# Batches sorted by adapter, each group's pair of adapters copied from a DRAM scratch

### What is the reference?

```python
def cond(x, A, B, ids):                                # x (128, 32, 512), A (8, 512, 16), B (8, 16, 512)
    Bx = einsum('bni,bri->bnr', x, B[ids])
    return einsum('bnr,bor->bno', Bx, A[ids])
def ffn(x, gate_w, gate_s, up_w, up_s, down_w, down_s):  # D_FF = 1376
    gate = x @ (gate_w * gate_s).T
    up = x @ (up_w * up_s).T
    return (silu(gate) * up) @ (down_w * down_s).T
out = x + ffn(cond(x, L0_cond_A, L0_cond_B, itok_B_3_7), ...)
```

### What does the change do?

The batches are sorted by adapter id (group 0 stays as it is). The split AG is stored, adapter by adapter, to a DRAM scratch, and for every group from 1 on the rows of its first and its last adapter are copied from there into one of two buffers; group 1's copy is made in three parts as the stages finish. B is kept with its high and low parts next to each other, and the pair's columns are copied likewise. The four-slot table, the selections that filled its slot 0, the twelve fills of the other slots, and GpSimd's masking of w by slot are gone. A group with ids beyond its first and last takes four passes over the AG of all adapters. The masked u is split in a high and a low part, and the spread is two fp32r products on 64 rows in place of one fp32 product. The scales are broadcast by three DMAs; rows of ids are widened with bf16 products instead of fp32; the warm-up products are 3, 5 and 2 at three places instead of 6 at one.

```diff
-WARMUP = 6
-FIRST_COPY = 3
+WARMUP = (3, 5, 2)
-SR = HALVES * R
-UW = 2 * SR
+AR = 2 * R
+UW = PAIR * AR
...
         @block.sync
-            sp.dma_start(scale_row, s_gu).then_inc(scales_in, 16)
+            def load_scales(n):
+                at, width = 2 * CHUNKS[n][0], 2 * CHUNKS[n][1]
+                sp.dma_start(scales[:, at:at + width], s_gu[:, at:at + width].to_broadcast([P, width])).then_inc(scales_in[n], 16)
...
-            def fill_slots():
-                ...
+            def store_ag(n):
+                sp.wait_ge(ag_hi_ready, n + 1)
+                sp.wait_ge(ag_lo_ready, n + 1)
+                for part, ag_part in enumerate((ag_hi, ag_lo)):
+                    sp.dma_start(ag_split[:, part, :, ag_columns(n)], ag_part[:, ag_columns(n)].bitcast(F32)).then_inc(ag_stored[n // 2], 16)
+
+            def first_ag(n):
+                f0, width = CHUNKS[n]
+                sp.wait_ge(ag_stored[n], 64)
+                for place, a in enumerate(first_pair):
+                    for w_part in range(2):
+                        dst = ag_cur[1][pair_rows(w_part, place), :].bitcast(F32).rearrange("p (k f) -> p k f", k=2)[:, :, f0:f0 + width]
+                        src = ag_split[bass.ds(a, 1)].rearrange("a q r (k f) -> (a q r) k f", k=2)[:, :, f0:f0 + width]
+                        sp.dma_start(dst, src).then_inc(first_ag_in[n], 16)
+
+            load_scales(0)
+            sp.wait_ge(b_in, 16)
+            load_scales(1)
             sp.wait_ge(order_ready, 1)
             sp.wait_ge(raw_cast[0], 1)
             load_x(1)
+            load_scales(2)
...
+            store_ag(0)
+            store_ag(1)
             sp.wait_ge(a_split, 1)
             sp.wait_ge(b_split, 1)
-            sp.wait_ge(w_in[3], 16)
             load_x(2)
-            sp.wait_ge(ag_scaled, 2 * NC)
-            load_x(3)
-            fill_slots()
-            load_x(4)
-            load_x(5)
+            first_ag(0)
+            store_ag(2)
+            store_ag(3)
+            first_ag(1)
+            store_ag(4)
+            store_ag(5)
+            first_ag(2)
+            for g in range(3, X_RING):
+                load_x(g)
...
         @block.gpsimd
-            pool.wait_ge(rows_in, 16)
+            pool.wait_ge(a_in, 16)
             for n in range(1, 2 * NC):
                 pool.dma_start(gt(n), w_gu[:, w_offset(n):w_offset(n) + DC * w_width(n)]).then_inc(w_in[n], 16)
...
             def copy_ag(g):
-                slot = slot_of(pool, copied_slots[1], g)
+                pair = adapters_of(pool, adapters["adapter_of_ag"], g)
                 pool.wait_ge(gu_ready, (g - 1) * NS)
...
-                pool.dma_start(ag_cur[g % 2][:, :].bitcast(F32), ag_all[:, bass.ds(slot * AGW, AGW)].bitcast(F32))\
-                    .then_inc(ag_in[g % 2], 16)
+                for place, a in enumerate(pair):
+                    for w_part in range(2):
+                        pool.dma_start(ag_cur[g % 2][pair_rows(w_part, place), :].bitcast(F32),
+                                       ag_split[bass.ds(a, 1)].rearrange("a q r f -> (a q r) f")).then_inc(ag_in[g % 2], 16)
...
         @block.scalar
+            def um_high(g):
+                act.wait_ge(um_ready, g + 1)
+                reached(act, gu_ready, (g - 1) * NS)
+                copy(um_hi[:, g % 2, :], um[:, :]).then_inc(um_hi_ready, 1)
...
                     take_gate(g, c)
-                    if c == 2 and g + 1 < NG:
+                    if c == 3 and g + 1 < NG:
                         w_high(g + 1)
-                    if c == 3 and g + 2 < NG:
+                    split_high(g, c)
+                    if c == 1 and g + 1 < NG:
+                        um_high(g + 1)
+                    if c == 1 and g + 2 < NG:
                         x_high(g + 2)
-                    split_high(g, c)
...
         @block.vector
+            def um_low(g):
+                dve.wait_ge(um_hi_ready, g + 1)
+                nc.vector.tensor_tensor(um_lo[:, g % 2, :], um[:, :], um_hi[:, g % 2, :], ALU.subtract).then_inc(um_split, 1)
...
         @block.tensor
-            def spread_u(g, route):
...
-                with pe.If(route[1] == 0):
-                    nc.tensor.matmul(w_ps, ks[0:UW, 0:P], um[0:UW, :], start=True, stop=True).then_inc(w_ready, 1)
-                with pe.Else():
-                    nc.tensor.matmul(w_ps, ks[:, P:2 * P], um[:, :], start=True, stop=True).then_inc(w_ready, 1)
+            def spread_u(g):
...
+                pe.wait_ge(um_split, g + 1)
+                reached(pe, w_copied, g - 1)
+                nc.tensor.matmul(w_ps, spread[:, :], um_lo[0:UW, g % 2, :], start=True, stop=False)
+                nc.tensor.matmul(w_ps, spread[:, :], um_hi[0:UW, g % 2, :], start=False, stop=True).then_inc(w_ready, 1)
...
+                with pe.If(route == 0):
+                    products([(ag_cur[g % 2], 0, w[:, g % 2, :])])
                 with pe.Else():
-                    with pe.If(meets == 1):
-                        ...
+                    any_adapters()
...
             pe.wait_ge(warm_ready, 1)
-            for _ in range(WARMUP):
-                nc.tensor.matmul(bank[6][:, :], warm[:, 0:P], warm[:, :], start=True, stop=True)
+            warm_up(WARMUP[0])
             widen_rows()
-            broadcast_scales(0)
-            broadcast_scales(1)
+            warm_up(WARMUP[1])
             sort_products()
+            warm_up(WARMUP[2])
             ag_products(0)
-            broadcast_scales(2)
-            broadcast_scales(3)
...
-            select(0)
-            select(1)
             down_ranks(1, route_of(1))
             gate_up(0, 4, None)
-            select(2)
-            select(3)
-            spread_u(1, route_of(1))
+            spread_u(1)
             gate_up(0, 5, None)
-            select(4)
-            select(5)
```

More of the change, by code:

```diff
@@ L19 @@
 F = 1376
-HALVES, SLOTS = 2, 4
+PAIR = 2
 PER = 8
@@ L34, with spread_selector @@
 AGW = 2 * F
-WARMUP = 6
-FIRST_COPY = 3
+WARMUP = (3, 5, 2)
 X_RING = 6
-SR = HALVES * R
-UW = 2 * SR
+AR = 2 * R
+UW = PAIR * AR
 PIECES = 4
 SLICES = (15, 15, 15, 15, 14, 14)
-IDS, NUMBER, KEY, ADAPTER, HALF = range(5)
-NROWS = 5
-SUM_SLOT, SUM_ALL, SELHI, SELLO = 0, 1, 2, 3
+IDS, RAISE, NUMBER, ADAPTER, PLACE = 0, P, 2 * P, 2 * P + P // 2, 3 * P
+NROWS = PLACE + P // 2
 def row_constants():
     b = np.arange(P)
[L51 to L69, removed]
+    raised = np.where(b < PER, 0, P).astype(np.float32)
+    bf = [v.astype(mybir.dt.np(BF16)) for v in (b, b // R, b // AR % PAIR)]
+    return np.concatenate([raised.view(np.int32)] + [v.view(np.int32) for v in bf])
+def spread_selector():
+    src, dst = np.arange(UW)[:, None], np.arange(P)[None, :]
+    same = (src // AR == dst // AR % PAIR) & (src % AR // 2 == dst % R)
+    return same.astype(mybir.dt.np(BF16))
 def reached(engine, sem, count):
@@ L94, in sem @@
             return ctx.enter_context(nc.semaphore(name))
[L96 to L101, removed]
+        cols = sb("row_numbers", [P, 4], F32)
+        key_col, adapter_of_row, place_of_row = cols[:, 0:1], cols[:, 2:3], cols[:, 3:4]
+        batch_no = sb("batch_no", [P, 1], BF16)
+        kb = sb("spread_const", [UW, P], BF16)
+        spread = sb("spread", [UW, P], F32R)
+        ones_row = sb("ones_row", [1, P], BF16)
+        ids_bf, raised_bf = sb("ids_bf", [1, P], BF16), sb("raised_bf", [1, P], BF16)
         silu = sb("silu", [P, 2, CW], F32)
         silu_flat = silu[:, :, :].rearrange("p a b -> p (a b)")
[L106 to L112, removed]
+        rows_raw = silu_flat[0:1, 0:NROWS].bitcast(I32)
+        number_bf, adapter_bf, place_bf = [silu_flat[0:1, n:n + P // 2].bitcast(BF16) for n in (NUMBER, ADAPTER, PLACE)]
+        before = silu_flat[:, 5 * P:6 * P]
+        permute, ids_wide = silu_flat[:, 6 * P:6 * P + P // 2].bitcast(BF16), silu_flat[:, 7 * P:7 * P + P // 2].bitcast(BF16)
         place = sb("place", [P, 1], F32)
@@ L166, in program @@
         consts_in, a_in, b_in = sem("consts_in"), sem("a_in"), sem("b_in")
-        scales_in, down_scale_in = sem("scales_in"), sem("down_scale_in")
+        scales_in, down_scale_in = [sem(f"scales_in{n}") for n in range(NC)], sem("down_scale_in")
         raw_in, raw_cast = [sem("raw_in0"), sem("raw_in1")], [sem("raw_cast_dve"), sem("raw_cast_act")]
@@ L174, in program @@
         b_cur_in = [sem("b_cur_in0"), sem("b_cur_in1")]
[L175 to L176 removed]
+        routes_ready = sem("routes_ready")
         ag_ready, ag_scaled, ag_hi_ready, ag_lo_ready = sem("ag_ready"), sem("ag_scaled"), sem("ag_hi_ready"), sem("ag_lo_ready")
[L178 removed]
+        ag_stored, first_ag_in = [sem(f"ag_stored{n}") for n in range(NC)], [sem(f"first_ag_in{n}") for n in range(NC)]
         x_loaded = [sem(f"x_loaded{n}") for n in range(X_RING)]
@@ L230, in x_loads, with adapters_of, pair_rows @@
             return 16 * PER * turn + (16 if g % X_RING == 0 else 16 * PER)
-        def slot_of(engine, register, g):
```

(147 more changed lines are left out.)

170 lines of the change are left out of this document (56 added, 114 removed).

### Where does the old version spend its time?

How to read it: one execution, slowest core, us unless ns; L and a number is a source line. 1 busy time by engine, 2 the same in 40 slices (tenths; PEclk the granted TensorE clock), 3 DMA queues, 4 the chain that set the end, 5 groups by cost and what they waited for, 6 DMA issues and landing times.

```text
span 296.4 us, 6722 instructions
## 1 busy us (share of the span) xinstructions
PE 285.8 (96%) x2146; PEld 267.6 (90%) x2146; DVE 181.6 (61%) x326; ACT 140.4 (47%) x247; POOL 130.1 (44%) x182
## 2 busy tenths in 40 slices
PE   8999996999998999999999999999999999999993
PEld 4568885999998999999999999999999999999993
DVE  2444654476776566676767657757677675876711
ACT  4333556454545354545455455545464645554500
POOL 6043636273726437191919190908264644330000
PEclk9979998999999999999999999999999999999999
DMA  7999228998482745648382737292827364742122
GB/s 277 420 403 346 45 73 170 222 201 248 119 252 59 206 123 148 199 110 248 89 240 72 250 83 267 76 277 77 278 81 244 113 179 133 227 118 79 38 82 60
DMA packets 42639, 51.35 MB, mean 173 GB/s; under 512 B 7410, under 2 KB 38258, under 8 KB 40147
## 3 DMA queue, kind: packets, MB, share of 16 engines
q0 software_dynamic: 4128, 27.76, 29.2%
q1 hardware_dynamic: 37300, 21.04, 27.6%
q10 hardware_dynamic: 1152, 1.70, 1.7%
HBM read 17.58 MB, written 8.39 MB: 88 GB/s over the span
## 4 chain that ended last, share of the span: by engine, by line
PE 94%; ACT 2%; issue 1%; DVE 1%; POOL 0%; DVEq 0%; ACTq 0%
PE bank L831 58%; PE bank L764 18%; PE bank L732 7%; PE bank L708 4%; PE bank L751 3%; PE bank L688 2%; PE bank L838 1%; DVE h L597 1%; PE bank L678 1%; PE bank L681 1%; ACT ag_all L388 0%; POOL ag_lo L328 0%; ACT xt_hi L388 0%; PE bank L753 0%; PE bank L694 0%
## 5 line engine op out<-in xcount | busy, mean ns | idle before, releaser
L831 PE MATMUL bank<-h_split,down_t 128*128 128x256 f32 (+1 forms) x1408 | 190.0, 284 | 1.3 <-issue 1.3
L831 PEld LDWEIGHTS bank<-h_split,down_t 128*128 128x128 f32 (+1 forms) x1408 | 177.3, 191 | 5.6 <-issue 5.5
L602 DVE TENSOR_TENSOR h_split<-h,h_split 128x512 fp32r<-128x512 f32 x96 | 70.9, 738 | 46.1 <-ACT h_split L388 46.0
L388 ACT ACTIVATE h_split<-h 128x512 fp32r<-128x512 f32 (+2 forms) x97 | 58.0, 598 | 59.2 <-DVE h L597 58.5
L336 POOL TENSOR_TENSOR w_slot<-w,slot_mask 128x256 fp32r<-128x256 f32 x60 | 38.3, 666 | 106.5 <-DVE w L591 105.6
L597 DVE TENSOR_TENSOR h<-silu,bank 128x512 f32<-128x512 f32 x96 | 61.4, 640 | 36.0 <-ACT silu L428 35.0
L428 ACT ACTIVATE silu<-bank 128x512 f32<-128x512 f32 x96 | 53.7, 559 | 47.1 <-PE bank L764 47.1
L323 POOL TENSOR_TENSOR xt_lo<-x_ring,xt_hi 128x256 fp32r<-128x256 f32 x60 | 50.0, 864 | 7.4 <-ACT xt_hi L388 7.4
L610 DVE SCALAR_TENSOR_TENSOR x_ring<-bank,down_scale,x_ring 128x256 f32<-128x256 f32 x64 | 30.5, 477 | 8.4 <-PE bank L831 8.4
L764 PE MATMUL bank<-w,ag_lo 128*128 128x256 f32 (+1 forms) x154 | 25.1, 282 | 0.0
L764 PEld LDWEIGHTS bank<-w,ag_lo 128*128 128x128 f32 (+1 forms) x154 | 21.1, 187 | 0.1
(11 more groups left out here) (91 smaller groups left out, 214.1 us busy)
## 6 DMA issues: line engine op xcount, KB each, us to landing
ag_lo<-ag_all POOLq DMA_DIRECT2D x7, 1376.0 KB, 6.9
ag_hi<-ag_all POOLq DMA_DIRECT2D x6, 1376.0 KB, 7.5
x_ring<-x_in_dram SPq DMA_DIRECT2D x120, 64.0 KB, 2.7
out_dram<-x_ring SPq DMA_DIRECT2D x120, 64.0 KB, 2.1
h_split<-w_gu_dram POOLq DMA_DIRECT2D x3, 1024.0 KB, 10.7
down_t<-w_down_dram POOLq DMA_DIRECT2D x4, 704.0 KB, 19.0
ag_all<-ag_hi SPq DMA_DIRECT2D x6, 344.0 KB, 6.7
ag_all<-ag_lo SPq DMA_DIRECT2D x6, 344.0 KB, 6.4
```

Of the source, the lines that this page charges most:

```text
L388: return nc.scalar.activation(dst, src, ACT.Copy)
L602: nc.vector.tensor_tensor(split_part(g, 1, c), used(h, s % 2, c), split_part(g, 0, c), ALU.subtract).then_inc(lo_ready, 1)
L831: last = nc.tensor.matmul(y_ps[q % 2], down_t[0:size, c, n, :], h_split[0:size, g % 2, part, n, :], start=start, stop=stop)
```

### How long did it take before?

| | before |
|---|---|
| time, median of 3 | 297.29 us |
| profiled execution, its own time | 298.25 us |
| its span | 296.4 us |
| TensorE busy | 285.8 us (96%) |
| VectorE busy | 181.6 us (61%) |
| ScalarE busy | 140.4 us (47%) |
| GpSimd busy | 130.1 us (44%) |
| mean granted clock of TensorE | 0.987 of full speed |
| TensorE's share of the chain that ended last | 94% |

### What was expected?

Behind the start the kernel was taken as bound by TensorE, with waits running from product to product. 297.3 less 12 (passes, ranks, spread) less 8 (start) gave 277; the forecast was 277.5 us, range 271 to 285.

### Faster or slower?

Change in run time: +2.9%.

| | before | after |
|---|---|---|
| time, median of 4 | 297.81 us | 306.64 us |
| ratio after to before | | 1.0292, 95% interval 1.0228 to 1.0356 |
| span of the profiled execution | 296.4 us | 303.9 us |
| its own time | 298.25 us | 305.57 us |
| TensorE busy | 285.8 us (96%) | 267.7 us (88%) |

What follows compares the result with a forecast made beforehand.

Steps and rivals of the forecast that it cites:

- Cheaper steady groups: Behind the start, on TensorE's chain: fewer passes, fewer rank products and a cheaper spread together save 12 us.
- one pass everywhere: Every group behind the first meets at most two adapters and takes one pass: 44 products less, 5.2 us.
- ranks: The two groups that had two passes form their ranks with 8 products instead of 16: 1.9 us.
- the spread: Two products at 0.24 us replace an fp32 spread of 0.63 us; 14 spreads behind the start give about 5 us.
- The copy of the pair causes no wait: Same 1.4 MB as the slot's copy, which landed in 6.9 us, with most of a 14 us group to land.
- The rival named there: DRAM row reads take say 16 us, 14 groups each wait about 2 us or more: 305 us; chance of slower 0.03.
- The start gives 8 us back: Ahead of group 1, broadcasts, column copies and selections go away: 8 us, so group 1 starts near 41.5 instead of 49.54.

### Why was the prediction wrong?

The forecast was 277.5 us, in a range of 271 to 285; the measured time is 306.6.

**Cheaper steady groups: right.** It said that groups behind the start save 12 us: one pass everywhere 5.2, ranks 1.9, the spread 5. From the rank products of group 3 to the last product the kernel took 213.2 us instead of 224.1, 10.9 less. That the sum comes so close is in part luck. The spread was mis-sized: two fp32r products were put at 0.24 us and took 0.43, against 0.63 for the fp32 product, so it gave 0.2 us a group, under 3 us in all. The other 8.2 us are the passes and ranks, as forecast, and about 1.3 us in which TensorE had stood idle in the kernel before (busy for 198.74 of the 200 us from 90 us on, now for all of them).

**The copy of the pair causes no wait: right in the steady part, and that was all it looked at.** The four copies of a pair from DRAM landed in 6.5 us (median), the slot's copy before in 6.9, and TensorE was busy for 200.00 of the 200 us from 90 us on. The rival named there, slow DRAM reads in every group, did not occur; that its 305 us lie near the measured 306.6 is accident, for it put the loss into all groups, where none is.

**The start gives 8 us back: wrong, and this step decides the result.** It added up the work that goes away before group 1 (broadcasts and selections on TensorE, copies on ScalarE) as if that set the time there, and it noted that "the first pair needs a store and a load" without giving that road a time. Group 1 began 5.5 us later than before, at 55.08 us and not near 41.5, and the rank products of group 3 came 18.65 us later. Two things were missed.

The first and main one: group 1's pair has to pass through DRAM on SyncE's in-order program, with six pairs of stores, three groups of loads and the waits between them, and x of group 3 is issued behind it, from 68.2 us on instead of 38.9. There it meets GpSimd's copy of group 2's pair (issued at 64.3 us), isn't complete until 76.2 us, and TensorE stands 11.2 us in group 1, with a lower clock behind it. The cause is shown by leaving out the loads of group 1's pair and their waits, with group 1's products reading an operand that lies in SBUF: the time fell from 306.6 to 294.0 us (ratio to before 0.9863), the hole vanished, and the rank products of group 3 came 12.7 us earlier. It is not one late transfer: loading x of group 3 earlier moved the hole to the pair's last part (ratio 1.0313), and taking away two waits for stores alone gave a ratio of 1.0209 against 1.0292, since x then landed at 74.8 us, behind GpSimd's copy. Nor is it the scales' 1.4 MB: without them the ratio was 1.0197. How the loss divides between the pair's waits, its bytes and the time to issue its loads was not separated.

The second: the transfers of the start. The prediction took the DMA engines as full until about 20 us; in the kernel before they are over 90% busy until 31 us, and x of group 1, issued from 14.1 us on, has landed at 29.6 and is used at 34.55. The change puts the scales' 1.4 MB and the first stores of AG into this time. 16 KB of constants, issued at 19.8 us, were then used at 35.6, and VectorE and TensorE were held up by them. With constants and scales issued earlier, x of group 1 landed at 36.6 us, 7 us later than in the kernel before, and group 1 began at 49.50 us, against 49.54. Without the scales it began at 51.36 instead of 55.08, and x of group 1 still landed only at 32.3 us, although its loads were issued 3.4 us earlier than in the kernel before. So in each of these kernels x of group 1 landed later than before the change, and TensorE's freed work brought nothing. How much it is worth stays open, since no run took this work away and left the transfers as they were; an estimate from the 29.6 and 34.55 us is that x of group 1 alone, with its loads issued as they were, would have limited it to about 5 us.

The sum of the two stretches is 18.65 - 10.9 = 7.8 us, the spans differ by 7.5. The saving was real and the start ate it: with group 1's pair kept off DMA the kernel is 1.4% faster than before (0.6 to 2.2%). That kernel leaves out group 1's own pair; one that brings it by another road than DRAM has its cost still to be shown.

### What carries over to other kernels?

An engine that is 90% busy at the start of a kernel need not be all that sets the time there: before crediting work taken away, look up when each input that the next stage needs is issued and landed, and what the change adds ahead of it. When data that was made on the chip is sent through DRAM, give the first use its own sum, in the order of the queue that carries it, and ask which later loads stand behind it; the steady state says nothing of it. And if moving one late transfer leaves the time unchanged, look at when the hole ends, not where it is: here it ended at 76 to 82 us in eight kernels, and that pointed to a chain of transfers and not to any one.

### What did the runs show of the hardware?

Two queues on the same DMA engines share them unequally. From 66 to 70 us of the kernel after, by queue (packets, MB, share of the 16 engines' time), GpSimd's copy of the pair beside loads on SyncE's queue:

```profile
q0 software_dynamic: 111, 0.87, 89.6%
q1 hardware_dynamic: 84, 0.10, 12.1%
```

And from 74 to 78 us, when that copy is done:

```profile
q1 hardware_dynamic: 1303, 0.59, 58.3%
```

In the first stretch SyncE's queue (q1) has the last loads of group 1's pair and the first ones of x of group 3. Packets are about even in number, and those of GpSimd's copy are more than six times larger (7.8 KB against 1.2), so SyncE's queue gets an eighth of the time; alone, it moved six times the bytes in as long a stretch, in 15 times as many packets. The 64 KB loads of x issued in the first stretch took 5.8 us to land (median); those of group 3 in the kernel before, with no other queue's data beside them, 1.9. The Trainium skill, in "DMA: Bandwidth & Descriptors", section "Queues, rings and completion order", says that each engine takes turns between the queues that have work, a whole packet at a time; the even number of packets agrees with it, if the profile counts the same packets.

TensorE's clock costs time after a hole. After the hole of 11.2 us the chain of the kernel after reads:

```profile
78.67 1.21 PE bank L731 x4
79.88 3.08 PE bank L775 x14
...
86.17 0.95 PE bank L700 x8
```

Four products took 1.21 us, against 0.47 in the steady part. From this point to the next rank products it is 7.50 us here and 5.38 in a steady group (139.52 to 144.90), so this hole cost 2.1 us beyond its length. TensorE had run nothing from 67.5 us to the end of the hole; the granted clock was 0.50, the lower of its two levels (1.2 GHz), from 78.67 to 81.5 us, and 1.00 (2.4 GHz) again from 82.96 us on.
